# A mixture-of-experts kernel: ranks copied out of PSUM, one signal for the slots, and other orders on ScalarE and VectorE

### Which function is being tuned?

```python
xn = layernorm(x)
h = layernorm(xn) * ln_w + ln_b
Q, K, V = split(h @ W_in + b_in)                 # 3 x 256 wide
Q, K = rope_half(Q), rope_half(K)
A = sum(K / norm(K) * V, over the 256 tokens)    # one row per batch
s = (A[:, None, :] * Q) @ W_out + b_out + xn
probs = softmax(xn @ gate_weight.T)              # 8 experts
w = normalised weights of the two largest
moe = sum over experts e: w_e * ((silu(xn @ gate_e.T) * (xn @ up_e.T)) @ down_e.T)   # 256 -> 512 -> 256
out = x + s * silu(moe)
```

### What does the change do?

VectorE copies ranks and counts out of PSUM into a new tile `ranks` (`ranks_out`), and `slots` works from there. TensorE waits for that copy instead of the slots before it writes the bank again. The slots' arithmetic is one multiply and one addition instead of a combined instruction, and both halves of the integer slots are written by one last copy with one signal. GpSimd waits once for it, ahead of its wait for the zero fill. ScalarE takes the first part of the weights ahead of `copy_right(0)`, the first queries around `norms(0)`, and the third group of queries before batch 1. In the last stage `sum_rows` of the piece three further on comes after `finish`, where before that of the next piece, from piece 3 on, came ahead of `finish`.

```diff
--- before.py
+++ after.py
@@ -154,6 +154,7 @@
         both = sb("both", [P, ET])
         cum = sb("cum", [P, ET])
         slot = sb("slot", [P, ET])
+        ranks = sb("ranks", [P, ET + E])
         rt = sb("rt", [P, 8, NT])
 
         wts = sb("wts", [P, NT])
@@ -276,7 +277,7 @@
 
         s_ones = sem("s_ones"); s_fill = sem("s_fill"); s_mv = sem("s_mv"); s_dev = sem("s_dev"); s_nb = sem("s_nb"); s_nb1 = sem("s_nb1")
         s_h = sem("s_h"); s_h_dve = sem("s_h_dve"); s_xn = sem("s_xn"); s_xn_act = sem("s_xn_act"); s_hTp = sem("s_hTp"); s_hTh = sem("s_hTh"); s_hTl = sem("s_hTl")
-        s_logit = sem("s_logit"); s_lT = sem("s_lT"); s_rows = sem("s_rows"); s_pick = sem("s_pick"); s_pos = sem("s_pos")
+        s_logit = sem("s_logit"); s_lT = sem("s_lT"); s_rows = sem("s_rows"); s_pick = sem("s_pick"); s_pos = sem("s_pos"); s_ranks = sem("s_ranks")
         s_ahead = sem("s_ahead"); s_slots = sem("s_slots"); s_jobs = sem("s_jobs"); s_second = sem("s_second"); s_ex = sem("s_ex"); s_share = sem("s_share")
 
         s_kvp = sem("s_kvp"); s_qp = sem("s_qp"); s_qc = sem("s_qc"); s_rot = sem("s_rot"); s_right = sem("s_right"); s_rope = sem("s_rope"); s_kn = sem("s_kn"); s_krec = sem("s_krec"); s_prod = sem("s_prod")
@@ -473,6 +474,7 @@
 
             weights()
 
+            pool.wait_ge(s_slots, 1)
             pool.wait_ge(s_zfill, 16)
             def scatter(c, t):
                 if t < NT - POOL_TILES:
@@ -489,10 +491,8 @@
                 pool.wait_ge(s_scat_lo[n], 16 * SWAPS)
                 link(pool.tensor_scalar(xn[:, tiles, WEIGHT], wts[:, tiles], 1.0, None, ALU.mult))
 
-            pool.wait_ge(s_slots, 1)
             for t in range(NT):
                 scatter(0, t)
-            pool.wait_ge(s_slots, 2)
             for n in range(NT // SWAPS - 1):
                 second_weights(n)
             for t in range(NT):
@@ -694,21 +694,22 @@
             act.wait_ge(s_second, 1)
             act.activation(rt[:, 7, :], rt[:, 2, :], ACT.Exp).then_inc(s_ex, 1)
             act.activation(unused[:, 2:3], ones[:, 0:1], ACT.Sqrt)
+            high_part(0, 0)
             copy_right(0)
-            high_part(0, 0)
+            queries_out(0, 0)
             norms(0)
+            queries_out(0, 1)
             high_part(0, 1)
-            for g in range(2):
-                queries_out(g, 0)
-                queries_out(g, 1)
+            queries_out(1, 0)
+            queries_out(1, 1)
+            queries_out(2, 0)
+            queries_out(2, 1)
             for b in range(1, B):
                 copy_right(b)
                 if b == B - 1:
                     turned(0, 0, bank[4])
                 norms(b)
                 if b == 1:
-                    queries_out(2, 0)
-                    queries_out(2, 1)
                     high_part(0, 2)
                     high_part(0, 3)
                     queries_out(3, 0)
@@ -1033,7 +1034,7 @@
             project(2)
             queries(3, 0)
 
-            pe.wait_ge(s_slots, 1)
+            pe.wait_ge(s_ranks, 1)
             mix(0)
             project(3)
             queries(3, 1)
@@ -1196,24 +1197,28 @@
                 link(dve.tensor_scalar(larger, ex, 1.0, None, ALU.add))
                 dve.reciprocal(larger, larger).then_inc(s_share, 1)
 
+            def ranks_out():
+                dve.wait_ge(s_pos, 1)
+                dve.tensor_copy(ranks[:, :], bank[7][:, 0:ET + E]).then_inc(s_ranks, 1)
+
             def slots():
 
-                dve.wait_ge(s_pos, 1)
-                count = bank[7][:, ET:ET + E]
+                dve.wait_ge(s_ranks, 1)
+                count = ranks[:, ET:ET + E]
                 link(dve.tensor_tensor(et(tmp[:, :]), count.rearrange("p (e a) -> p e a", a=1).broadcast_to([P, E, NT]),
                                        et(cst[:, C_GRID:C_GRID + ET]), ALU.is_gt))
                 link(dve.tensor_reduce(nblk[:, :], et(tmp[:, :]), AX_X, ALU.add))
                 link(dve.tensor_tensor_scan(blk_end[:, :], ones[:, 0:E], nblk[:, :], 0.0, ALU.mult, ALU.add))
                 link(dve.tensor_tensor(blk_beg[:, :], blk_end[:, :], nblk[:, :], ALU.subtract))
-                link(dve.scalar_tensor_tensor(
-                    et(slot[:, :]), blk_beg[:, :].rearrange("p (e a) -> p e a", a=1).broadcast_to([P, E, NT]), float(P),
-                    et(bank[7][:, 0:ET]), ALU.mult, ALU.add))
+                link(dve.tensor_scalar(blk_beg[:, :], blk_beg[:, :], float(P), None, ALU.mult))
+                link(dve.tensor_tensor(et(slot[:, :]), et(ranks[:, 0:ET]),
+                                       blk_beg[:, :].rearrange("p (e a) -> p e a", a=1).broadcast_to([P, E, NT]), ALU.add))
                 link(dve.tensor_tensor(slot[:, :], slot[:, :], both[:, :], ALU.mult))
 
                 link(dve.tensor_reduce(slots_f[:, 1, :], te(slot[:, :]), AX_X, ALU.max))
                 link(dve.tensor_reduce(slots_f[:, 0, :], te(slot[:, :]), AX_X, ALU.add))
-                dve.tensor_tensor(slots_i[:, 0, :], slots_f[:, 0, :], slots_f[:, 1, :], ALU.subtract).then_inc(s_slots, 1)
-                dve.tensor_copy(slots_i[:, 1, :], slots_f[:, 1, :]).then_inc(s_slots, 1)
+                link(dve.tensor_tensor(slots_f[:, 0, :], slots_f[:, 0, :], slots_f[:, 1, :], ALU.subtract))
+                dve.tensor_copy(slots_i[:, :, :], slots_f[:, :, :]).then_inc(s_slots, 1)
 
             def rotate(b):
 
@@ -1284,6 +1289,7 @@
             route_largest()
             route_second()
             rotate(0)
+            ranks_out()
             slots()
             products(0)
             rotate(1)
@@ -1396,9 +1402,9 @@
             for k in range(LEAD):
                 sum_rows(k)
             for n in range(len(PIECES)):
-                if n + 1 >= LEAD and n + 1 < len(PIECES):
-                    sum_rows(n + 1)
                 finish(n)
+                if n + LEAD < len(PIECES):
+                    sum_rows(n + LEAD)
 
 
 def _constants():
```

### What does the profiler show before the change?

How to read it: one execution, slowest core, us unless ns; L and a number is a source line. 1 busy time by engine, 2 the same in 40 slices (tenths; PEclk the granted TensorE clock), 3 DMA queues, 4 the chain that set the end, 5 groups by cost and what they waited for, 6 DMA issues and landing times.

```text
span 285.6 us, 6372 instructions
## 1 busy us (share of the span) xinstructions
PE 272.1 (95%) x1704; PEld 240.4 (84%) x1705; DVE 163.2 (57%) x406; ACT 134.0 (47%) x300; POOL 195.4 (68%) x175
## 2 busy tenths in 40 slices
PE   7789999998897999999999999999999999999993
PEld 7457978997785889898989898989898989888992
DVE  3597786697374676766676434343434333333886
ACT  3556856657643645555454434342424243433222
POOL 3879937777789699189698279539509706777760
PEclk9689999999899999999999999999999999999999
DMA  6999999366425626315517315744741114544574
GB/s 203 390 362 350 345 386 356 127 231 219 148 100 150 222 58 205 118 49 195 140 56 213 122 57 158 249 131 134 237 168 56 57 56 130 149 129 122 170 227 149
DMA packets 33938, 50.88 MB, mean 178 GB/s; under 512 B 3073, under 2 KB 29441, under 8 KB 32898
## 3 DMA queue, kind: packets, MB, share of 16 engines
q1 hardware_dynamic: 28832, 32.52, 34.8%
q0 software_dynamic: 4800, 18.09, 20.5%
q10 hardware_dynamic: 290, 0.08, 0.1%
HBM read 28.48 MB, written 22.21 MB: 177 GB/s over the span
## 4 chain that ended last, share of the span: by engine, by line
PE 56%; POOL 21%; issue 9%; DMA 6%; DVE 5%; ACT 1%; POOLq 1%; SPq 0%; DVEq 0%; ACTq 0%
PE bank L974 29%; PE bank L996 15%; POOL rows L482 10%; PE bank L983 4%; POOL xs L579 4%; POOL gu_h L573 3%; POOL gu_l L573 3%; PE bank L947 2%; DMA rows<-xn,slots_i 2%; PE bank L869 2%; DMA xs<-given,slots_i 1%; PE bank L847 1%; PE bank L823 1%; DMA xs<-in_x 1%; ACT work_j L592 1%
## 5 line engine op out<-in xcount | busy, mean ns | idle before, releaser
L974 PE MATMUL bank<-gu_h,parts_j 128*128 x312 | 101.6, 407 | 0.1
L974 PEld LDWEIGHTS bank<-gu_h,parts_j 128*128 128x128 f32 x312 | 56.2, 190 | 10.1 <-issue 0.3
L974 PE MATMUL bank<-gu_l,parts_j 128*128 x156 | 61.6, 395 | 0.0
L1315 DVE TENSOR_TENSOR parts_j<-bank,parts_j 128x512 fp32r<-128x512 f32 x39 | 27.0, 692 | 56.7 <-ACT parts_j L737 56.7
L996 PE MATMUL bank<-dn_h,parts_j 128*128 x312 | 56.9, 280 | 0.3 <-DVE parts_j L1315 0.3
L996 PEld LDWEIGHTS bank<-dn_h,parts_j 128*128 128x128 f32 x312 | 50.3, 188 | 3.5 <-issue 0.5
L742 ACT ACTIVATE work_j<-bank 128x256 f32<-128x256 f32 x39 | 15.0, 385 | 77.6 <-PE bank L996 77.6
L1309 DVE SCALAR_TENSOR_TENSOR work_j<-bank,wrow,work_j 128x512 f32<-128x512 f32 x39 | 29.2, 749 | 37.0 <-PE bank L974 37.0
L510 POOL TENSOR_TENSOR gu_h<-st_gu,ones 128x2048 fp32r<-128x2048 f32 x6 | 21.6, 3600 | 35.5 <-PE bank L996 35.5
L996 PE MATMUL bank<-dn_l,parts_j 128*128 x156 | 43.6, 280 | 0.0
L482 POOL DMA_INDIRECT rows<-xn,slots_i x32 | 32.0, 1001 | 13.5 <-issue 12.4
(11 more groups left out here) (170 smaller groups left out, 475.7 us busy)
## 6 DMA issues: line engine op xcount, KB each, us to landing
st_gu<-in_w_gu POOLq DMA_DIRECT2D x6, 1024.0 KB, 5.3
rows<-parts_j SPq DMA_DIRECT2D x1, 5304.0 KB, 27.4
xg<-rows SPq DMA_DIRECT2D x39, 136.0 KB
given<-parts_j SPq DMA_DIRECT2D x1, 4992.0 KB, 22.6
given<-work_j SPq DMA_DIRECT2D x39, 128.0 KB, 1.9
work_j<-in_w_dn POOLq DMA_DIRECT2D x6, 512.0 KB, 4.3
st_gu<-in_w_gu SPq DMA_DIRECT2D x2, 1024.0 KB, 9.0
work_a<-in_x SPq DMA_DIRECT2D x4, 512.0 KB, 4.4
```

The source lines that it names most:

```text
L974: ins = pe.matmul(bank[2 * up + u][:, :], a[:, u, k, :], c, start=(n == 0), stop=(n == 3 * KD - 1))
L1315: dve.tensor_tensor(dT_l[:, u, :, :], bank[4][:, :], dT_h[:, u, :, :].bitcast(F32), ALU.subtract).then_inc(s_dT, 1)
```

### What were the times without the change?

| | |
|---|---|
| median of 3 executions | 287.39 us (287.36 to 289.74) |
| the profiled execution, its own time | 287.39 us |
| its span in the profile | 285.6 us |
| granted clock of TensorE, mean | 0.982 of full speed |
| busy: TensorE matmuls / VectorE / ScalarE / GpSimd | 272.1 / 163.2 / 134.0 / 195.4 us |
| chain that ended last: TensorE / GpSimd / issue / DMA / VectorE | 56 / 21 / 9 / 6 / 5% |

### What was predicted before the run?

Two stretches were taken to set the end: slots to scatters to TensorE's third job, and VectorE's finishes behind the last gathers. 287.4 + 0.7 + 1.3 = 289.4 us, range 286.9 to 291.4.

### Did it help?

The kernel now needs 0.87% more time.

| | before | after |
|---|---|---|
| median | 287.94 us (20 runs) | 290.49 us (20 runs) |
| ratio, with its 95% interval | | 1.0087 (1.0061 to 1.0112) |
| the profiled execution, its own time | 287.39 us | 290.00 us |
| its span | 285.6 us | 288.2 us |
| mean granted clock | 0.982 | 0.976 |

A forecast was written before the change was run, and what follows sets the result against it.

The forecast's parts named there:

- a longer chain of slots: Routing, ahead of the first scatter: three short VectorE steps (0.30, 0.18, 0.19 us) plus 0.02 us between them, +0.7 us.
- a third pair finish behind the last gathers: VectorE's last stage: a piece's finish stands three sums behind instead of two; one more product and addition, about +1.3 us.
- a little of the finish might be hidden in the waits for the last gathers: VectorE's last stage: only a little of the additional 1.3 us can be hidden in waits for the last two gathers.
- whatever delays the slots delays the first of the 32 scatters: After routing: the first scatter follows the slots, and its delay moves the kernel's end by as much; here +0.7 us.
- a possible gain: Between slots and first scatter: the 1.9 us might turn out shorter, though nothing seen does it; faster by over 1%: 0.05.
- the later norms stay inside TensorE's slack of 2.03 us: Before TensorE's third job: ScalarE's new order moves work within the slack, second batch's norms come later, 0 us on the end.

### Why the prediction had the direction and the range, and where it went wrong

The forecast was 289.4 us, 2.0 us more than before, from two terms: +0.7 us for a longer chain of slots and +1.3 us for a third pair finish behind the last gathers. Measured were 290.49 against 287.94 us, +2.5 us or a ratio of 1.0087 (1.0061 to 1.0112). The main cause is the new order of sums and finishes in VectorE's last stage, which puts a third pair finish behind the last pair's gather. Alone it took 289.46 against 287.09 us, a ratio of 1.0093 (1.0063 to 1.0123); the whole change with the old order put back had a ratio of 1.0028 (1.0005 to 1.0051).

**The last stage: the mechanism right, the size too small.** The forecast was a third pair finish behind the last pair's gather, +1.3 us. VectorE works in the order of its program: in the profile after it stood idle for 2.29 us at the last pair's sum, while two finishes whose sums were done stood behind it. The new order has the sum of piece k before the finish of piece k-2, the old one before that of piece k-1. So the work behind the last pair's gather grew from two pair finishes to three, from 5.59 to 6.92 us, as forecast. With a lead of 2 sums instead of 3 in the new form it was 5.61 us, and the kernel took no longer than before (1.0007, 0.9970 to 1.0045). The term of 1.3 us measured 2.7 us (1.8 to 3.5) alone; as the part of the whole change it is 1.7 us, an estimate with bounds of 0.7 to 2.7 us, which hold 1.3. The prediction said that a little of the finish might be hidden in the waits for the last gathers. In the two profiles nothing was hidden. The wait ahead of the last pair's sum grew by 1.32 us (2.29 against 0.97 us in the two profiles), since a finish that used to fill this time now stands behind it. From the start of the last of the 32 gathers to the end of the span it was 8.9 to 10.5 us in the seven profiles with the old order or a lead of 2, and 11.1 and 11.5 us in the two with the new order and a lead of 3. So some 2 us arise there, and 1.33 us of them are the finish. The rest would be gathers that landed later, and these vary by as much from one execution to the next (40.7 to 42.3 us from the first gather to the last pair's sum with the old order, 42.1 us twice with the new one). Whether the new order makes them later is open. With a lead of 4 there were 8.48 us behind the last pair's gather, yet the ratio was 1.0063 (1.0028 to 1.0098), not more than with 3.

**The slots: the size about right, by luck.** The prediction took it that whatever delays the slots delays the first of the 32 scatters. The three further steps on VectorE did cost what their rows said: the slots came 0.75 us later after the scan of the picks with this part alone. But the first scatter began 6.77 us after the scan, against 6.73 us before. Between slots and scatter lay 1.9 us that no row explains; the prediction saw it, called it a possible gain, and took it for a fixed time after the slots. About 0.8 us of it was slack: later slots used it up, and in the one profile where they came later still (with a lead of 4 in the last stage alone, 5.94 us after the scan instead of 4.85) the scatter moved, to 7.01 us. The order of GpSimd's waits isn't the reason for it (with only that changed, the scatter came 6.78 us after the scan), and the reason is not known. The failed step is the inference from an interval after the last releaser shown, "issue", to a dependence on that releaser.

What this part costs comes from elsewhere: with the ranks and slots alone the kernel had a ratio of 1.0050 (1.0018 to 1.0083), about 1.4 us, and TensorE's 30 jobs between two results took 145.69 us instead of 145.09 us. A tile of the same size that nothing uses, in the same place, had the same 145.69 us, at a ratio of 1.0024. A new tile of 544 bytes per partition moves every tile behind it, and in the traces TensorE's matmuls then run 0.02 us a job slower, 0.74 us over the 37 jobs behind the wait for the scatters. That the unused tile makes the whole kernel slower is not shown: its interval (0.9993 to 1.0055) includes 1, and its median was that of the kernel before. Nor was it tried which tile's place matters. The other 0.7 us of this part's 1.4 us lie within its interval.

**ScalarE's order: forecast 0 us, measured a small gain.** Alone it had a ratio of 0.9971 (0.9942 to 0.9999), about 0.8 us faster. The forecast that the later norms stay inside TensorE's slack of 2.03 us ahead of the third job held: with this order alone it still idled 1.26 us there. What it left out is that the stage of the scatters ran 0.2 to 0.7 us shorter in each of the three profiles with this order. The cause of that is open.

**The sum.** +2.7, +1.4 and -0.8 us for the three parts make 3.3 us, and the change measured 2.5 us, inside the intervals of the parts. The total came near by luck in one term: the 0.7 us of the slots came out right because an effect that was not thought of, the place of the tiles, has in the traces the size of the one that did not happen.

**What the two profiles alone would have told wrongly.** In the profile after, TensorE's granted clock was 0.50 (1.2 GHz) from 87 to 90 us, after it had idled 2.86 us for the third job's rows, and 1.14 us were lost there. In the kernel with the old last stage and the same work up to that point it was 1.00 in this stretch. The dip fell ahead of the wait in that run (0.68 from 68 to 72 us), and TensorE still idled 1.92 us for the rows. What brings it isn't shown: in both kernels TensorE stood idle for most of the microsecond from 68 to 69 us (busy 0.37 and 0.11 us), and then the clock fell in the one and stayed at 1.00 in the other. The Trainium skill, TensorE: Matmul & The Clock Gate, section "What's actually happening", says that the throttled state is the default and that activity releases it, with the engine at either 1.2 or 2.4 GHz. The trace agrees on the two levels: 0.50 and 1.00 are what the short stretches show.

### What carries over to other kernels?

When an engine works in program order and some of its instructions wait for transfers, count what stands behind the last transfer that lands, not how far ahead the next piece is started: looking ahead by one more piece puts one more finish behind the end. An interval called "issue" after a releaser isn't shown to be tied to it. When a change moves the releaser, keep the rival that the interval is partly slack. An edit that adds a tile should be timed against the same kernel with the tile unused, since it moves all that lie behind it.

### What did the runs show of the hardware that was not expected?

- The place of tiles in on-chip memory seems to set TensorE's pace a little: 4.856 us for a job of 24 matmuls and 6 transposes with 544 bytes per partition more ahead of its operands, 4.836 us without. The same 4.856 us stood in four profiles on different kernels, 4.836 us in five without the tile. One profile without the tile had 4.783 us, and what made it so is open.
- The first indirect transfer of GpSimd came 6.66 to 6.80 us after the scan in VectorE's routing in nine of the ten profiles, with the slots ready anything from 4.8 to 5.7 us after it.
- The last gathers landed 3 to 5 us after their issue, and the spread decides which sum of the last stage waits. The Trainium skill, DMA: Bandwidth & Descriptors, section "Latency and other measured facts", has the access to device memory at 0.2 us on average and 2 us at high load; that load is the reason here is shown by no run.
